# Attention weights turned through DRAM: from two half tiles in whole halves to four in pairs of heads, with new orders on every engine

## The chip, the cores and the metric

The kernel runs on the 8 cores of one Trainium2 chip. Each core computes 1024 of the 8192 tokens and the cores do not talk to each other. The metric is the device time of the slowest core, in microseconds (us). Before the change it is 149.16 us, the median of three runs (148.54 to 149.35).

## The reference, cut to what matters

```python
x = x + attention(layernorm(x), ctx, ctx)      # 16 heads of 32, 128 keys, softmax over the keys
x = x + tanh(((layernorm(x) @ weight) @ aux_weight1) @ aux_weight2 + bias)
```

with x of 4 x 2048 x 512 and a context of 4 x 128 x 512. The attention has projections for queries, keys, values and output, all 512 x 512, with biases. The three matrices of the second line are first multiplied into one, which every core does for itself.

## The kernel before, in words

A core works on 4 tiles of 256 tokens (t = 0 to 3), each two blocks of 128 (s = 0, 1). Every large product is made of three passes over operands split in a high and a low part: high times high, and the two mixed ones. So each weight is loaded, its high part cast (steps `hi`, L296) and its low part subtracted (`lo`, L301). A product of 128 x 512 by 512 x 512 is 12 matmuls of 512 columns; one of the queries (`Q`) is 12 of 256.

The setup is: fold 0 (`WH`, `W.0`: 48 matmuls, L656), the product w1 w0 accumulated chunk by chunk as the loads arrive; fold 1 (`W.1`: 48 matmuls, L649), its product with w2, into the weight `wf`; the keys (`K`, then turned in `KT`) and the values (`V`). `HOLD` is a matmul on ones that computes nothing; `WARM_UP` counts those at the start. The high part of fold 0 is cast by ScalarE (`fhi.0`, L479), the low part by VectorE (`flo.0`, L539).

A tile then goes: TensorE turns the normalised x (`XT`), multiplies the queries (`Q`), and makes the scores of eight heads at a time (`S`, L746; a half tile is eight heads' worth in four units, n = 0 to 3 or 4 to 7). For each unit VectorE takes maxima (`max`, L554), ScalarE makes four exponentials (`exp`, L491), VectorE the reciprocal (`rec`), GpSimd the normalisation (`norm`, L465). The product with the values (`X`, L774) needs the probabilities turned. This is done in one of two ways. Either TensorE turns a unit with four transposes (`T`, L757) and ScalarE or VectorE copies it out of PSUM (`copy`, L392). Or the half tile goes through DRAM: VectorE turns blocks of 32 x 32 in place (`tp`, L618), four DMAs write 32 partitions each to DRAM (L430), and one DMA reads everything back with the blocks in their new places (L434). In the kernel before, two of the eight half tiles take the second way: the first halves of tiles 1 and 2, as `move.1.0` and `move.2.0`.

After `X` come `chi` and `clo` (the split of the attention's output, L499, L563), `O` (output projection), `res` and `ystat` (residual and statistics), `yrstd`, `ynorm`, `Z` (transpose), `zhi`, `zlo`, `F` (12 matmuls with `wf`), `arg`, `tanh`, `res2` and `store`.

The order of everything is written by hand: one list for each engine in `ORDER`, and `LOADS` for the input DMAs. The SyncE queue issues all loads, moves and stores one after another, and an engine that waits holds back everything behind it in its list. The four PSUM banks outside the scores are handed out in turn along TensorE's list, so a step also waits until the step four places earlier has been read.

## Time and profile before

| what | value |
|---|---|
| median of three runs | 149.16 us |
| the profiled execution | 149.24 us |
| its slowest core, first to last instruction | 147.4 us |
| outside that span | 1.8 us |
| TensorE busy | 137.5 us, 93% |
| VectorE, ScalarE, GpSimd busy | 75%, 61%, 51% |
| bytes moved by DMA | 17.24 MB |

The span is that of the slowest of 8 cores (145.2 to 147.4 us). A share near 100% means that an engine has little idle time; where the others are lower it says nothing on which wait ends last in a given stretch. The timeline is read for that. Several views list single instructions with a start and a length; matmuls are pipelined, so the length of a group of them is longer than the distance to the next group's start.

### The profile page before, as it was taken

What the parts mean: (1) busy time and instruction counts of PE and PEld (TensorE: products, weight loads), DVE (VectorE), ACT (ScalarE), POOL (GpSimd) and SP (SyncE); (2) the same over time, 40 slices, a digit from 0 to 9 for tenths busy, and PEclk for the clock granted to TensorE, in tenths of its full rate; (3) what the DMA queues carried; (4) which work ended last, traced back from release to release, by engine and by line L of the source; (5) the groups of instructions that cost most, each with busy time, mean ns of one, the idle gap of its engine ahead of it and who ended that gap; (6) DMA issues with size and microseconds to landing.
All of it is one profiled execution on the core that took longest, in us unless ns stands there. A gap on an engine that the chain in (4) does not pass through costs nothing.

```text
span 147.4 us, 3172 instructions; the slowest of 8 cores (145.2 to 147.4 us)
## 1 busy us (share of the span) xinstructions
PE 137.5 (93%) x1094; PEld 115.4 (78%) x1094; DVE 110.0 (75%) x230; ACT 90.3 (61%) x342; POOL 75.9 (51%) x77
## 2 busy tenths in 40 slices
PE   7889997999999799999999999999999999999960
PEld 7767885888999689885887979888878885888860
DVE  0529999689859687698979859889669886667560
ACT  3033663471549999898965993969889756012430
POOL 1653303501995899673057560438699990071330
PEclk9999999999999999999999999999999999999999
DMA  5999999999200000001928004927010012000215
GB/s 146 188 319 310 312 332 353 318 263 292 93 4 2 0 4 0 2 4 28 197 67 282 2 0 130 196 54 269 4 71 0 0 71 76 0 0 0 76 71 142
DMA packets 8223, 17.24 MB, mean 117 GB/s; under 512 B 1040, under 2 KB 1296, under 8 KB 7952
## 3 DMA queue, kind: packets, MB, share of 16 engines
q1 hardware_dynamic: 8208, 17.05, 40.0%
q8 instruction: 9, 0.15, 0.4%
q14 instruction: 6, 0.05, 0.1%
HBM read 12.85 MB, written 4.19 MB: 116 GB/s over the span
## 4 chain that ended last, share of the span: by engine, by line
PE 62%; ACT 9%; DMA 8%; DVE 7%; SPq 6%; POOL 3%; issue 2%; DVEq 0%; ACTq 0%
PE ps L649 46%; DMA w_raw<-in_w 8%; ACT probs L491 7%; PE ps L757 6%; SPq L414 5%; PE ps L774 4%; PE ps L746 4%; PE ps L671 2%; POOL probs L465 2%; DVE neg_max L554 2%; POOL w_lo L301 1%; DVE ctx_o L563 1%; DVE xn_t L569 1%; ACT q L512 0%; DVE probs L618 0%
## 5 line engine op out<-in xcount | busy, mean ns | idle before, releaser
L491 ACT ACTIVATE probs<-ps,neg_max 128x128 f32<-128x128 f32 x128 | 45.0, 401 | 5.4 <-DVE neg_max L554 5.4
L465 POOL TENSOR_TENSOR probs<-probs,rden 128x512 f32<-128x512 f32 x32 | 32.8, 1045 | 15.0 <-DVE rden L559 15.0
L491 ACT ACTIVATION_READ_ACCUMULATOR probs<-ps,neg_max 128x1 f32 x128 | 30.9, 241 | 0.0
L554 DVE TENSOR_REDUCE neg_max<-ps 128x4 f32<-128x512 f32 x32 | 20.3, 676 | 3.1 <-PE ps L746 3.1
L649 PE MATMUL ps<-xn_t,wq_hi 128*128 128x256 f32 x128 | 19.4, 284 | 0.1
L649 PE MATMUL ps<-wo_hi,ctx_o 128*128 128x512 f32 x64 | 17.1, 396 | 0.4 <-ACT ctx_o L499 0.2
L649 PEld LDWEIGHTS ps<-xn_t,wq_hi 128*128 128x128 f32 x128 | 16.5, 188 | 0.6 <-DVE probs_t L392 0.3
L649 PEld LDWEIGHTS ps<-wo_hi,ctx_o 128*128 128x128 f32 x64 | 11.6, 188 | 3.0 <-issue 0.8
L459 POOL TENSOR_TENSOR rstd<-ve,minus_half 128x1 f32<-128x1 f32 x8 | 5.0, 633 | 17.3 <-DVE ve L612 17.3
L757 PE MATMUL ps<-ident,probs 128*128 128x128 f32 x96 | 12.4, 274 | 0.2 <-POOL probs L465 0.2
L757 PEld LDWEIGHTS ps<-ident,probs 128*128 128x128 f32 x96 | 10.8, 141 | 1.3 <-DVE x_sb L601 0.4
L301 POOL TENSOR_TENSOR w_lo<-w_raw,w_hi 128x512 fp32r<-128x512 f32 x5 | 6.4, 1282 | 9.7 <-ACT w_hi L296 6.3
L746 PEld LDWEIGHTS ps<-keys,q 32*128 32x128 f32 x256 | 8.0, 186 | 3.3 <-issue 3.3
L344 POOL TENSOR_TENSOR x_sb<-x_sb,b_o 128x512 f32<-128x512 f32 x8 | 10.5, 1332 | 0.0
L746 PE MATMUL ps<-keys,q 32*128 32x128 f32 x256 | 9.4, 282 | 1.1 <-ACT probs L491 0.9
L649 PE MATMUL ps<-xn_t,wq_lo 128*128 128x256 f32 x64 | 10.1, 278 | 0.0
L512 ACT ACTIVATE q<-ps,b_q 128x256 f32<-128x256 f32 x16 | 7.5, 536 | 2.6 <-PE ps L649 2.6
L356 POOL TENSOR_TENSOR work<-work,x_sb 128x512 f32<-128x512 f32 x4 | 5.1, 1287 | 7.7 <-ACT work L523 7.7
L301 POOL TENSOR_TENSOR wv_lo<-wv_raw,wv_hi 128x512 fp32r<-128x512 f32 x3 | 4.0, 1329 | 9.7 <-DVE wv_hi L296 9.7
L392 ACT COPY probs_t<-ps 128x512 f32<-128x512 f32 x11 | 6.5, 614 | 3.9 <-PE ps L757 3.9
L523 ACT ACTIVATE work<-work 128x512 f32<-128x512 f32 (+1 forms) x9 | 5.3, 584 | 5.9 <-DVE work L582 5.9
L392 DVE COPY probs_t<-ps 128x512 f32<-128x512 f32 x13 | 8.5, 680 | 0.4 <-PE ps L757 0.3
(104 smaller groups left out, 297.9 us busy)
## 6 DMA issues: line engine op xcount, KB each, us to landing
w_raw<-in_w SPq DMA_DIRECT2D x8, 256.0 KB, 8.9
x_sb<-in_x SPq DMA_DIRECT2D x4, 512.0 KB, 11.9
passed<-probs SPq DMA_DIRECT2D x8, 256.0 KB, 5.2
probs_t<-passed SPq DMA_DIRECT2D x2, 1024.0 KB, 5.9
out_y<-work SPq DMA_DIRECT2D x7, 256.0 KB, 2.5
w_raw<-in_w_t SPq DMA_DIRECT2D x4, 256.0 KB, 7.3
wk_raw<-in_wk_t SPq DMA_DIRECT2D x4, 256.0 KB, 8.7
wq_raw<-in_wq_t SPq DMA_DIRECT2D x4, 256.0 KB, 12.3
```

The costliest lines, as they stand in the source:

```text
L301: eng.tensor_tensor(lo[w][:, part], raw[w][:, part], hi[w][:, part].bitcast(F32), ALU.subtract).then_inc(whole_lo[w] if w in WHOLE else w_ ...
L344: eng.tensor_tensor(x_sb[t][:, s], x_sb[t][:, s], b_o[:], ALU.add).then_inc(biased, 1)
L392: copy(dst, bank("T", t, n).rearrange("p (i b k) -> p i b k", i=SLOTS, b=BLOCKS)).then_inc(copied[n], 1)
L414: sp.dma_start(raw[w][:, int(k)], weight_in[w][int(k)]).then_inc(in_w[w][int(k)], 16)
L465: nc.gpsimd.tensor_tensor(unit(t, n), unit(t, n), by_row, ALU.mult).then_inc(norm_done, 1)
L491: last = nc.scalar.activation(unit(t, n)[:, :, i], scores, ACT.Exp, bias=neg_max[:, n, i:i + 1], accum_out=den[:, n, i:i + 1])
L512: nc.scalar.activation(q[t % 2][:, c], bank("Q", t, c)[:, 0:TOK], ACT.Identity, bias=b_q[:, c:c + 1]).then_inc(q_done, 1)
L554: nc.vector.tensor_reduce(neg_max[:, n], by_slot(ps[:, SCORE_BANKS[n % HG]]), AX.X, ALU.max, negate=True).then_inc(max_done, 1)
L649: last = nc.tensor.matmul(dst, lhs(a, k), rhs(b, k), start=(j == 0 and k == 0), stop=(j == len(passes) - 1 and k == C - 1))
L746: last = nc.tensor.matmul(by_slot(ps[:, SCORE_BANKS[h]])[:, i], q[t % 2][rows, CH * half + c, s * P:(s + 1) * P], keys[rows, CH * half + c ...
L757: last = nc.tensor.transpose(by_slot(dst)[:, i], src, ident[:])
L774: last = nc.tensor.matmul(dst[HD * h:HD * (h + 1), c * TOK:(c + 1) * TOK], vals[:, f:f + HD], by_token(probs_t[half][:, :, h], c), start=T ...
```

## The change

Four half tiles, both halves of tiles 1 and 2, now go through DRAM, each as two pairs of heads: `pass` writes a pair (four DMAs), `fetch` reads it back (one DMA), and each pair has its own semaphores and its own place in DRAM. The 32 transposes of the second halves of these tiles and their 8 copies go; 8 in-place turns by VectorE come. The last chunk of fold 0 ends row by row (`fold_row_ready`), so that its casts can start one by one, and the first step of fold 1 and the first block of `O` wait for the high parts one at a time. All the lists and the load order are new: w2 is loaded and fold 1 begins before the keys, and fold 1's last step `W.1.3` comes after the first scores.

```diff
--- before.py
+++ after.py
@@ -42,6 +42,8 @@
 SLOTS = CH * SUB
 UNITS = HALVES * HG
 BLOCK = 32
+PAIR = 2
+PAIRS = UNITS // PAIR
 BLOCKS = P // BLOCK
 EPS = 1e-5
 HI, LO = 0, 1
...
-WARM_UP = 12
+WARM_UP = 10
 
 
 LOADS = """
-w0.0 w1.0 w1.1 wk.3 w0.1 x0 w1.2 w0.2 wk.0 w0.3 w1.3 ctx w2.1 wk.1 w2.3 wk.2 w2.2 w2.0 x1 bk wq.0 wq.3 wq.2 wq.1
-wo.3 wo.0 wv.3 wv.0 x2 wo.2 wv.2 bo bv bq wv.1 bf wo.1 x3
+w1.0 w0.0 w0.1 w1.1 x0 w0.2 w1.2 w0.3 w1.3 w2.1 w2.3 w2.2 w2.0 ctx wk.0 wq.0 wk.2 wq.3 wq.2 wq.1 wk.1 bq wk.3 wv.1 wv.3
+x1 bk wv.0 wo.3 wv.2 x2 bv bf wo.2 wo.1 bo wo.0 x3
 """
 ORDER = {
...
     "sync": """
-        move.1.0 store.0.0 move.2.0 store.0.1 store.1.0 store.1.1 store.2.0 store.2.1 store.3.0 store.3.1 store.3.2
-""",
+        pass.1.0 pass.1.1 fetch.1.0 fetch.1.1 pass.1.2 pass.1.3 fetch.1.2 fetch.1.3 pass.2.0 pass.2.1 fetch.2.0
+        pass.2.2 store.0.0 fetch.2.1 pass.2.3 fetch.2.2 fetch.2.3 store.0.1 store.1.0 store.1.1 store.2.0 store.2.1
+        store.3.0 store.3.1 store.3.2
+    """,
 }
...
@@ -125,7 +126,7 @@
 
 
 def halves_moved_by_dma():
-    return [(t, half) for name, t, half in steps_of("sync") if name == "move"]
+    return [(t, u // 2) for name, t, u in steps_of("sync") if name == "pass" and u % 2 == 0]
 
 
 def dense_banks():
...
-        turned = [sem(f"turned{half}") for half in range(HALVES)]
+        turned = [sem(f"turned{u}") for u in range(PAIRS)]
         copied = [sem(f"copied{n}") for n in range(UNITS)]
-        moved = [sem(f"moved{half}") for half in range(HALVES)]
-        passed_on = [sem(f"passed_on{half}") for half in range(HALVES)]
-        passed = nc.dram_tensor("passed", [HALVES, BLOCKS, BLOCK, BLOCKS, HG * SLOTS * BLOCK], F32, kind="Internal").ap()
+        moved = [sem(f"moved{u}") for u in range(PAIRS)]
+        passed_on = [sem(f"passed_on{u}") for u in range(PAIRS)]
+        passed = nc.dram_tensor("passed", [PAIRS, BLOCKS, BLOCK, BLOCKS, PAIR * SLOTS * BLOCK], F32, kind="Internal").ap()
 
         xn_hi, xn_lo, q_done = sem("xn_hi"), sem("xn_lo"), sem("q_done")
         ctx_hi, ctx_lo, zn_hi, zn_lo = sem("ctx_hi"), sem("ctx_lo"), sem("zn_hi"), sem("zn_lo")
...
@@ -359,28 +360,30 @@
 
             return ctx_o[part][:, CH * half:CH * (half + 1)].rearrange("p c t -> p (c t)")
 
-        def by_block(half):
-            return probs[:, half].rearrange("p (b h f) -> p b h f", b=BLOCKS, h=HG)
+        def by_block(u):
+            half, pair = divmod(u, HG // PAIR)
+            return probs[:, half].rearrange("p (g b h f) -> p g b h f", g=HG // PAIR, b=BLOCKS, h=PAIR)[:, pair]
 
         def unit(t, n):
 
             half, h = divmod(n, HG)
             if (t, half) in by_dma:
-                return by_block(half)[:, :, h].rearrange("p b (i k) -> p b i k", i=SLOTS)
+                return by_block(n // PAIR)[:, :, n % PAIR].rearrange("p b (i k) -> p b i k", i=SLOTS)
             return probs[:, half].rearrange("p (h i b k) -> p h b i k", h=HG, i=SLOTS, b=BLOCKS)[:, h]
 
         def wait_moved(eng, half, t):
 
-            eng.wait_ge(moved[half], 16 * count_moved(t, half))
+            for u in range(half * HG // PAIR, (half + 1) * HG // PAIR):
+                eng.wait_ge(moved[u], 16 * count_moved(t, half))
 
         def wait_probs_read(eng, t, n):
 
             half = n // HG
             if (t, half) in by_dma:
-                eng.wait_ge(passed_on[half], 16 * BLOCKS * count_moved(t, half))
+                eng.wait_ge(passed_on[n // PAIR], 16 * BLOCKS * count_moved(t, half))
             elif t >= 0:
 
-                last = n if (t + 1, half) not in by_dma else half * HG + HG - 1
+                last = n if (t + 1, half) not in by_dma else n // PAIR * PAIR + PAIR - 1
                 eng.wait_ge(ready["T"], count_transposed(t, last))
 
...
@@ -420,21 +423,25 @@
                 wait(sp, out_done[n], 1, t if n < SUB else 0, 0)
                 sp.dma_start(out[t, :, s, cols], work[:, s, cols]).then_inc(stored[s], 16)
 
-            def move(t, half):
-
-                sp.wait_ge(turned[half], count_moved(t, half))
+            def write_pair(t, u):
+
+                half = u * PAIR // HG
+                sp.wait_ge(turned[u], count_moved(t, half))
                 if count_moved(t, half) > 1:
-                    sp.wait_ge(moved[half], 16 * (count_moved(t, half) - 1))
+                    sp.wait_ge(moved[u], 16 * (count_moved(t, half) - 1))
                 for at in range(BLOCKS):
                     rows = slice(BLOCK * at, BLOCK * (at + 1))
-                    sp.dma_start(passed[half, :, :, at].rearrange("b k f -> k b f"),
-                                 by_block(half)[rows].rearrange("p b h f -> p b (h f)")).then_inc(passed_on[half], 16)
-                sp.wait_ge(passed_on[half], 16 * BLOCKS * count_moved(t, half))
+                    sp.dma_start(passed[u, :, :, at].rearrange("b k f -> k b f"),
+                                 by_block(u)[rows].rearrange("p b h f -> p b (h f)")).then_inc(passed_on[u], 16)
+
+            def read_pair(t, u):
+                half, pair = divmod(u, HG // PAIR)
+                sp.wait_ge(passed_on[u], 16 * BLOCKS * count_moved(t, half))
                 wait(sp, ready["X"], HALVES, t - 1, half)
-                sp.dma_start(probs_t[half][:].rearrange("p b h i k -> p (b h i k)"),
-                             passed[half].rearrange("b k a f -> (b k) (a f)")).then_inc(moved[half], 16)
-
-            run = {"store": store, "move": move}
+                sp.dma_start(probs_t[half][:, pair].rearrange("p b h i k -> p (b h i k)"),
+                             passed[u].rearrange("b k a f -> (b k) (a f)")).then_inc(moved[u], 16)
+
+            run = {"store": store, "pass": write_pair, "fetch": read_pair}
             for name, t, n in steps_of("sync"):
                 run[name](t, n)
...
@@ -475,7 +482,10 @@
         def _(act):
             def fold_high(j, c):
 
-                wait(act, ready["W"], C, j, c if j else C - 1)
+                if j == 0 and c < C - 1:
+                    act.wait_ge(fold_row_ready, c + 1)
+                else:
+                    wait(act, ready["W"], C, j, c)
                 nc.scalar.copy(hi[("w01", "wf")[j]][:, c], bank("W", j, c)).then_inc(fold_hi, 1)
 
             def scale_keys(*_):
@@ -614,10 +624,10 @@
             def turn(t, n):
 
                 wait(dve, norm_done, UNITS, t, n)
-                half, h = divmod(n, HG)
-                last = nc.vector.transpose(by_block(half)[:, :, h], by_block(half)[:, :, h])
-                if n % HG == HG - 1:
-                    last.then_inc(turned[n // HG], 1)
+                block = by_block(n // PAIR)[:, :, n % PAIR]
+                last = nc.vector.transpose(block, block)
+                if n % PAIR == PAIR - 1:
+                    last.then_inc(turned[n // PAIR], 1)
 
             run = {"flo": fold_low, "kbias": bias_keys, "vals": bias_values, "max": maxima,
                    "rec": reciprocals, "clo": context_low, "xlo": xn_t_low, "zlo": zn_t_low,
@@ -639,13 +649,15 @@
             for _ in range(WARM_UP):
                 hold()
 
-            def product(dst, lhs, rhs, passes=RHS_LOW_LAST, wait_low=None):
+            def product(dst, lhs, rhs, passes=RHS_LOW_LAST, wait_low=None, wait_high=None):
 
 
                 for j, (a, b) in enumerate(passes):
                     if wait_low and j == len(passes) - 1:
                         wait_low()
                     for k in range(C):
+                        if wait_high and j == 0:
+                            wait_high(k)
                         last = nc.tensor.matmul(dst, lhs(a, k), rhs(b, k), start=(j == 0 and k == 0),
...
@@ -693,11 +705,14 @@
                 wait_weight("wv")
                 return product(dst, weight("ctx"), weight("wv"))
 
+            def fold_rows(k, rows, passes):
+                return chunk_product(bank("W", 0, rows), weight_cols("w1", rows), weight("w0"), k, passes)
+
             def fold_chunk(k, passes):
 
                 for halves in passes:
                     for rows in range(C):
-                        last = chunk_product(bank("W", 0, rows), weight_cols("w1", rows), weight("w0"), k, (halves,))
+                        last = fold_rows(k, rows, (halves,))
                 return last
 
             def fold_high_halves(_, k):
@@ -709,12 +724,19 @@
                 if j == 0:
                     pe.wait_ge(w_lo["w0"][c], 1)
                     pe.wait_ge(w_lo["w1"][c], 1)
-                    return fold_chunk(c, RHS_LOW_LAST[1:])
+                    if c < C - 1:
+                        return fold_chunk(c, RHS_LOW_LAST[1:])
+
+                    for rows in range(C):
+                        last = fold_rows(c, rows, RHS_LOW_LAST[1:])
+                        if rows < C - 1:
+                            last.then_inc(fold_row_ready, 1)
+                    return last
 
                 dst = dense_bank("W", 1, c)
-                pe.wait_ge(fold_hi, C)
                 wait_weight("w2")
-                return product(dst, weight_cols("w01", c), weight("w2"), LHS_LOW_LAST, lambda: pe.wait_ge(fold_lo, C))
+                return product(dst, weight_cols("w01", c), weight("w2"), LHS_LOW_LAST, lambda: pe.wait_ge(fold_lo, C),
+                               lambda k: pe.wait_ge(fold_hi, k + 1) if c == 0 else None)
 
             def transpose_xn(t, s):
...
@@ -772,17 +795,17 @@
             def project(t, s):
                 dst = dense_bank("O", t, s)
-                wait(pe, ctx_hi, HALVES, t, HALVES - 1)
                 if t == 0:
                     wait_weight("wo")
                 return product(dst, lambda half, k: ctx_o[half][:, k, s * P:(s + 1) * P], weight("wo"), LHS_LOW_LAST,
-                               lambda: wait(pe, ctx_lo, HALVES, t, HALVES - 1))
+                               lambda: wait(pe, ctx_lo, HALVES, t, HALVES - 1),
+                               lambda k: wait(pe, ctx_hi, HALVES, t, k // CH) if s == 0 and k % CH == 0 else None)
 
             def transpose_zn(t, s):
                 dst = dense_bank("Z", t, s)
```

TensorE around fold 1, before: the transposes of x (L671), the keys (`wk`) and then fold 1 (`w2` by `w01`).

```order
L656 MATMUL ps<-w0_lo,w1_hi 128x512 x4
L671 MATMUL ps<-ident,xn 128x128 x8
L656 MATMUL ps<-wk_hi,ctx_t_hi 128x512
L656 MATMUL ps<-wk_hi,ctx_t_lo 128x512
L656 MATMUL ps<-wk_lo,ctx_t_hi 128x512
...
L649 MATMUL ps<-w2_hi,w01_hi 128x512 x4
L649 MATMUL ps<-w2_lo,w01_hi 128x512 x4
```

The same place in the changed kernel.

```order
L668 MATMUL ps<-w0_hi,w1_lo 128x512
L668 MATMUL ps<-w0_lo,w1_hi 128x512
L683 MATMUL ps<-ident,xn 128x128 x4
L661 MATMUL ps<-w2_hi,w01_hi 128x512 x4
L661 MATMUL ps<-w2_lo,w01_hi 128x512 x4
L661 MATMUL ps<-w2_hi,w01_lo 128x512 x4
...
L683 MATMUL ps<-ident,xn 128x128 x4
L668 MATMUL ps<-wk_hi,ctx_t_hi 128x512
```

Fold 1 has moved ahead of the keys, with one transpose of x ahead of it, and the last matmuls of fold 0 alternate by row.

TensorE around the second product with the values of tile 2, before (`probs_t1`; scores L746, transposes of probabilities L757).

```order
L757 MATMUL ps<-ident,probs 128x128 x16
L774 MATMUL ps<-probs_t0,vals 32x256 x8
L774 MATMUL ps<-probs_t1,vals 32x256 x8
L746 MATMUL ps<-keys,q1 128x128 x16
L757 MATMUL ps<-ident,probs 128x128 x4
L649 MATMUL ps<-wo_hi,ctx_o0 128x512 x4
```

The same place in the changed kernel (`probs_t1`).

```order
L779 MATMUL ps<-ident,probs 128x128 x4
L797 MATMUL ps<-probs_t0,vals 32x256 x8
L768 MATMUL ps<-keys,q1 128x128 x16
L779 MATMUL ps<-ident,probs 128x128 x4
L661 MATMUL ps<-wf_hi,zn_t_hi 128x512 x4
L661 MATMUL ps<-wf_lo,zn_t_hi 128x512 x4
L661 MATMUL ps<-wf_hi,zn_t_lo 128x512 x4
L779 MATMUL ps<-ident,probs 128x128 x8
L797 MATMUL ps<-probs_t1,vals 32x256 x8
L779 MATMUL ps<-ident,probs 128x128 x4
L661 MATMUL ps<-wo_hi,ctx_o0 128x512 x4
```

The second product has moved behind the scores of tile 3's second half, three units of transposes of tile 3 and a product `F`.

The SyncE queue behind the loads, before.

```order
L430 DMA passed<-probs 32x4x512 x4
L434 DMA probs_t0<-passed 128x2048
L421 DMA out_y<-work 128x512
L430 DMA passed<-probs 32x4x512 x4
L434 DMA probs_t0<-passed 128x2048
```

The same in the changed kernel.

```order
L434 DMA passed<-probs 32x4x256 x8
L441 DMA probs_t0<-passed 128x1024 x2
L434 DMA passed<-probs 32x4x256 x8
L441 DMA probs_t1<-passed 128x1024 x2
L434 DMA passed<-probs 32x4x256 x8
L441 DMA probs_t0<-passed 128x1024
L434 DMA passed<-probs 32x4x256 x4
L424 DMA out_y<-work 128x512
L441 DMA probs_t0<-passed 128x1024
L434 DMA passed<-probs 32x4x256 x4
L441 DMA probs_t1<-passed 128x1024 x2
```

Ten DMAs of the two moves have become forty of half the size, and one store stands between two of them.

## Rows read from the trace of the kernel before

**Rows 1.** The page: busy us, share, instructions; granted clock in 40 equal slices.

```profile
PE 137.5 (93%) x1094; PEld 115.4 (78%) x1094; DVE 110.0 (75%) x230; ACT 90.3 (61%) x342; POOL 75.9 (51%) x77
...
PEclk9999999999999999999999999999999999999999
```

**Rows 2.** Busy time by stretch: length, busy us (instructions), granted clock, DMA share, GB/s.

```profile
core 4: us, PE busy (x) PEld busy (x) DVE busy (x) ACT busy (x) POOL busy (x), PEclk, DMA share, GB/s
5.77:23.98 18.21, 16.35 (x74) 12.54 (x75) 14.03 (x26) 8.50 (x15) 7.23 (x6) 1.00 1.01 314
23.98:50.83 26.85, 25.92 (x197) 23.45 (x197) 21.64 (x48) 15.32 (x53) 14.23 (x13) 1.00 0.52 158
50.83:142.46 91.63, 90.79 (x800) 75.05 (x800) 70.90 (x151) 64.53 (x274) 51.53 (x51) 1.00 0.23 65
```

**Rows 3.** The chain that ended last: start us, length us, what.

```profile
10.48 11.36 DMA w_raw<-in_w
21.86 0.63 ACT w_hi L296
22.56 1.29 POOL w_lo L301
23.98 11.17 PE ps L649 x48
...
35.59 2.83 PE ps L649 x24
...
58.56 0.44 PE ps L757 x4
...
86.65 1.86 PE ps L774 x32
88.52 1.10 PE ps L746 x32
```

**Rows 4.** Timeline of TensorE: start us, length us, what, [idle before, releaser].

```profile
10.15 1.20 PE L656 MATMUL ps<-w_hi 128*128 128x512 f32 x4 [0.49 <-ACT w_hi L296]
...
50.83 1.17 PE L746 MATMUL ps<-keys,q 32*128 32x128 f32 x32 [0.92 <-ACT probs L491]
```

**Rows 5.** Timeline of VectorE: one cast of the loads.

```profile
16.78 1.21 DVE L296 CAST w_hi<-w_raw 128x512 fp32r<-128x512 f32 x1 [0.22 <-DMA w_raw<-in_w]
```

**Rows 6.** Timeline of ScalarE: first and last of 16 exponentials in one half tile.

```profile
60.89 0.37 ACT L491 ACTIVATE probs<-ps,neg_max 128x128 f32<-128x128 f32 x1 [0.71 <-DVE neg_max L554]
...
66.04 0.45 ACT L491 ACTIVATE probs<-ps,neg_max 128x128 f32<-128x128 f32 x1
```

**Rows 7.** Groups by line and shape: busy us, mean ns, idle before.

```profile
L554 DVE TENSOR_REDUCE neg_max<-ps 128x4 f32<-128x512 f32 x32 | 20.3, 676 | 3.1 <-PE ps L746 3.1
...
L392 DVE COPY probs_t<-ps 128x512 f32<-128x512 f32 x13 | 8.5, 680 | 0.4 <-PE ps L757 0.3
...
L601 DVE TENSOR_TENSOR x_sb<-ps,x_sb 128x512 f32<-128x512 f32 x8 | 5.5, 683 | 1.4 <-PE ps L649 1.4
...
L618 DVE STREAM_TRANSPOSE probs<-probs 128x512 f32<-128x512 f32 x8 | 5.2, 683 | 0.6 <-POOL probs L465 0.6
```

**Rows 8.** Timeline of the SyncE queue: the first half tile sent through DRAM.

```profile
68.68 2.87 SPq L430 DMA_DIRECT2D passed<-probs  x4
75.93 0.34 SPq L434 DMA_DIRECT2D probs_t<-passed  x1
```

**Rows 9.** What the SyncE queue waited for: total us, times, longest us.

```profile
SPq L434 <- DMA passed<-probs: 8.7, 2, 4.4
```

**Rows 10.** The page's DMA issues: KB each, median us from issue to landing.

```profile
passed<-probs SPq DMA_DIRECT2D x8, 256.0 KB, 5.2
probs_t<-passed SPq DMA_DIRECT2D x2, 1024.0 KB, 5.9
out_y<-work SPq DMA_DIRECT2D x7, 256.0 KB, 2.5
```

**Rows 11.** As rows 2, while the half tile of rows 8 is written.

```profile
69.50:75.40 5.90, 5.75 (x26) 4.75 (x27) 5.06 (x11) 5.90 (x34) 0.56 (x1) 1.00 0.87 179
```

100 lines of the change are left out of this document (49 added, 51 removed).

## The prediction

> **What bounds the kernel now.** I read the page's busy times first, then the busy times by stretch, the chain that ended last, and last the timelines at the places where the new order changes who comes first. TensorE is busy 137.5 us of 147.4 and its granted clock is in the top tenth in all 40 slices [rows 1], so it runs at the full level of 2.4 GHz and no slow clock is there to be won back. From the start of the second half of tile 0's scores at 50.83 to the last matmul at 142.46 it is busy 90.79 of 91.63 us [rows 2]. In this stretch only less work for TensorE makes the kernel shorter, as long as the others keep up; VectorE, ScalarE and GpSimd are busy 71, 65 and 52 us in it. Ahead of it the stretches 5.77 to 23.98 and 23.98 to 50.83 have idle time: 1.86 and 0.93 us by the busy times.
>
> The chain gives the pace of TensorE's pieces [rows 3]: 48 matmuls of 512 columns take 11.17 us, so 12 (one fold row, `K`, `O`, `F`) take 2.79; 24 of 256 columns take 2.83, so a `Q` takes 1.41; four transposes 0.44; one `S` 1.10; two `X` 1.86, so one 0.93. Where it loses: the queue of the loads. w2.0 lands at 21.84, ScalarE casts it in 0.63, GpSimd subtracts in 1.29, and fold 1 starts only at 23.98 [rows 3]. By the pieces the first stretch holds 11.17 (fold 0) + 0.88 (`XT`) + 2.79 (`K`) = 14.84 us of 18.21, so 3.4 are lost; in the second 25.7 of 26.85, so 1.1, nearly all of it the 0.92 that `S.0.1` waits for ScalarE's exponentials [rows 4]. That is 4.5 us in front of 50.83.
>
> **Part 1: the transposes that go.** Eight units with four transposes leave TensorE: 8 x 0.44 = 3.5 us [rows 3], all in the stretch without slack. Their 8 copies leave ScalarE and VectorE (0.68 us each on VectorE), and 8 turns of 0.68 come on VectorE [rows 7]. VectorE loses 4 copies and gets 8 turns, 2.7 us more in a stretch in which it is idle for about 20 us: nothing, where the turns are not late for the DMAs (part 3).
>
> **Part 2: the start.** The load order puts w2.0 in the 14th place of chunks of 256 KB (x0 counts two) instead of the 19th. The chunk that held the 14th place was cast as soon as it landed, at 16.78 [rows 5]; by the 314 GB/s of that stretch [rows 2] five places are 4.2 us, which from 21.84 gives 17.6. I take 17.2: with a cast of 0.63 [rows 3] and a subtraction of 0.68 on VectorE the last low part is there at 18.5. TensorE comes there at about the same time. Its first matmul is some 0.2 us later, since VectorE now subtracts w0.0 before it casts w1.0 (5.95 for 5.77). Chunk 1 waited for a cast until 10.15 [rows 4]; its two loads now stand in places 3 and 4 rather than 3 and 5, so it starts about at 9.9. Chunks 2 and 3 follow VectorE's casts and subtractions behind x0's statistics: fold 0 ends at about 18.4, `XT.0.0` at 18.8, and `fhi.0` is by then under way because rows are released one by one; fold 1 starts at 19.0 for 23.98. The keys, queries and `XT.0.1` come behind it. TensorE's work ahead of the new `S.0.1` is 22.34 (folds) + 1.76 (`XT`) + 2.79 + 0.44 + 6 x 1.41 + 1.10 = 36.9 us. From 5.95, with 1.2 us lost in fold 0, 0.2 before fold 1 and 0.3 at changes of shape, that gives 44.6. ScalarE's side of `S.0.1`: from the start of `S.0.0`, 1.10 + 0.68 for a maximum [rows 7], four exponential units of 1.38 (16 in 5.5 us, [rows 6]) and some 1.7 of casts and a bias: 9.0 us, against TensorE's 1.10 + 1.41 + 0.88 + 2.79 + 2.82 = 9.0. So the 0.92 goes, but just so. In the old order `S.0.1` stood behind two more `Q` and two `XT`, 3.7 us: 50.83 - 3.7 - 44.6 = 2.5 us are won. Both ends: none, if loads or casts are as late as before, and 4.5, if nothing waits.
>
> **Part 3: the waits that come.** Four product steps now wait for DRAM. The old trip of a half tile was 2.87 to issue four writes, 4.4 until they had landed, 0.34 and 5.9 for the read [rows 8 to 10]: 13.5 us. A pair has half the bytes. Issuing is four instructions as before, 2.87. What then? While the half tile was written the queue moved 179 GB/s [rows 11], so half a megabyte is 2.9 us, as long as the issuing, and only the last write's own landing is left; a store of 256 KB lands in 2.5 [rows 10]. I take 2.8. The read lies between that 2.5 and 5.9 for 1024 KB; for 512 KB 3.6. A pair's trip is 2.87 + 2.8 + 0.34 + 3.6 = 9.6, with 8.2 and 13.5 as the ends.
>
> The writes move less per us than the loads (314), and each touches 32 partitions only. The Trainium skill (SBUF — State Buffer, Door 1: The DMA port swizzle) says that a range of 32 partitions reaches 8 of the 16 ports and measures 189 GB/s there; the 179 of rows 11 agree. The same page (The DMA setup-cost knee) holds against this change that each transfer has about 2 us that its size does not shorten, so that two small trips cost more than one: an estimate by it is 2.87 + 2.7 + 0.34 + 3.2 = 9.1 us for a pair, no shorter than that, where mere halving of 13.5 would say 6.8.
>
> The room for it: the last pair of tile 1 is turned behind `S.2.0`, five VectorE steps of 0.68 after the scores' end: 1.10 + 3.4 = 4.5 us after their start. TensorE reaches `X.1.1` after 1.10 + 0.44 + 2.79 + 2.82 + 0.44 + 1.41 + 1.10 + 1.41 + 2.79 + 0.93 = 15.2 us. Room 10.7. For the last pair of tile 2, counted from `S.3.0`, the turn ends at about 3.2 (residual, statistics, maximum, turn) and `X.2.1` is reached after 1.10 + 2.79 + 2.79 + 0.44 + 0.44 + 0.93 + 1.10 + 0.44 + 2.79 + 0.88 = 13.7. Room 10.5. With 9.6 both are hidden, with 1 us to spare; at a trip of T they cost (T - 10.7) + (T - 10.5). The queue's 40 DMAs are 8 x 2.87 + 8 x 0.34 = 26 us over some 38, and the one store between them waits for a `res2` that is done before pair 3 is turned. Behind `X.2.1` on ScalarE stand a cast and then three exponential units of tile 3, so a late read there would hold these as well, but no longer than TensorE itself is held.
>
> ScalarE is the next to be late. `S.1.1` needs four exponential units after `S.1.0`: 1.10 + 0.68 + 5.5 + 0.54 = 7.8 us, while TensorE has 1.10 + 2.82 + 6 x 0.44 + 0.93 = 7.5 in between, and changes of shape. I take a wait of 0.6 for it and its like; ends 0 and 2.5. The row waits in `O` and fold 1 are worth 0.1 to 0.3 each and lie in these numbers. Ten instead of twelve warm-up matmuls end before the first weights: nothing, since the clock is full throughout [rows 1]. From the last transpose of tile 3 to the end the lists have the same TensorE pieces, and the last stores the same.
>
> **The sum.** -2.5 - 3.5 + 0.6 = -5.4 us. Against the profiled execution of 149.24 (span 147.4, and 1.8 around it) 143.8; the median stands 0.1 below that execution, so 143.7.
>
> **The rivals.** A: the trip is near its upper end, 12.5 to 13.5. Then 3.8 to 5.8 us are waited at `X.1.1` and `X.2.1` and the time is 147.5 to 149.5, say 148.0. For it: the packets are more and smaller, the read follows the write's completion. Against: half the bytes, and a store's 2.5. B: TensorE's work goes but the order around it costs it: the start gains 0.5 instead of 2.5, or ScalarE holds `S.1.1`, `S.2.0`, `S.2.1` by 0.7 each: 145.8. For it: ScalarE is busy 64.53 of 91.63 us [rows 2] but in long runs of exponentials, and its work shrinks by little. C, on the other side: packets of half the size take as long as whole ones, so a pair's writes take the half tile's 7.3 us, and the two pairs of a half queue behind each other, by 2.9 more: T = 2.87 + 4.4 + 2.9 + 0.34 + 5.9 = 16.4, a loss of 5.7 + 5.9 = 11.6 and a time of 155. It turns slower than before by more than 0.5% from T = 13.7 on. Against it is the 179 GB/s being a rate of bytes. D: the change does what it says but the first trip's wait alone comes, 1.5: 145.2; it lies in the main range.
>
> **How the numbers follow.** Main 0.60, A 0.15 (half of it inside 0.5% of before), B 0.17, C 0.08. This measurement can tell 0.5%, 0.75 us. Faster: 0.60 + 0.17 + 0.08 = 0.85; same 0.07; slower 0.08. Main's own range is 142.0 to 145.5. To leave out no more than 2 in 10 the range reaches over B to the lower part of A: 141.8 to 147.6.
>
> **What would show it.** TensorE: 64 transposes of probabilities and about 4 us less busy; fold 1 starting near 19; `S.0.1` near 44.6 without a wait; the last matmul near 137. The SyncE queue waiting about 2.8 us per pair for its writes and the reads landing in 3.6. No TensorE wait named for a DMA. It is wrong if such a wait of over 1 us stands ahead of `X.1.1` or `X.2.1`, or if fold 1 starts after 21.

## The result and the profile after

The changed kernel took 144.16 us (median of four runs, 143.10 to 146.26) beside 149.24 for the kernel before; the ratio is 0.965, with an interval from 0.955 to 0.974. Run again in a later comparison, beside 149.32, it took 144.26 us (six runs, 143.39 to 145.88), ratio 0.966, from 0.963 to 0.969. Forecast were 143.7 us. (Some executions, 146.26 and 145.88 among them, are slow, some with pairs of cores at a granted clock of 0.84; the ratios leave them out, two of five are left of `coarse`, and `new_start`, which has such pairs in all six, is read from the twelve cores of dies without them.)

The page of the changed kernel, slowest core, first the busy times and the slices, then the DMA issues (KB each, median us from issue to landing):

```profile
PE 134.6 (95%) x1058; PEld 112.2 (79%) x1058; DVE 111.3 (79%) x233; ACT 89.8 (64%) x341; POOL 75.3 (53%) x75
...
PEclk9999999999999999999999999999999999999998
DMA  5999999999700000037589598699830010100114
...
passed<-probs SPq DMA_DIRECT2D x32, 128.0 KB, 4.1
probs_t<-passed SPq DMA_DIRECT2D x8, 512.0 KB, 5.4
...
out_y<-work SPq DMA_DIRECT2D x7, 256.0 KB, 2.0
```

TensorE is busy 134.6 us where it was 137.5 [rows 1], with 1058 instructions for 1094. The DMA row now shows digits of 5 to 9 in slices 19 to 29, about 64 to 102 us. Its busy times by stretch, cut at the first matmul of fold 0, at fold 1, at `S.0.1` and at the last matmul (columns as in rows 2):

```profile
5.99:19.10 13.11, 12.96 (x58) 10.21 (x58) 9.26 (x19) 6.29 (x12) 3.38 (x3) 1.00 0.98 298
19.10:44.60 25.50, 25.50 (x181) 22.57 (x181) 22.24 (x44) 16.98 (x55) 13.81 (x11) 1.00 0.75 238
44.60:137.50 92.90, 91.51 (x801) 75.04 (x800) 77.46 (x165) 64.18 (x273) 57.30 (x55) 1.00 0.39 109
```

Up to `S.0.1` TensorE is idle for 0.15 us; it was idle for 2.8 [rows 2]. The last part is 92.90 long. It holds 3.7 us of work that stood ahead of `S.0.1` before, so 89.20 stand against 91.63 [rows 2], 2.4 us less. The chain that ended last shows how the start goes (start us, length us, what):

```profile
7.01 9.46 DMA w_raw<-in_w
16.50 0.63 ACT w_hi L297
17.15 1.29 DVE w_lo L302 x2
18.45 0.61 DVE w_lo L549
19.10 8.51 PE ps L661 x36
```

w2.0 lands at 16.48 where it landed at 21.84 [rows 3], and fold 1 starts at 19.10, 4.9 us earlier. And the timeline of TensorE has just four waits of note (start, length, what, [idle before, releaser]):

```profile
5.99 1.54 PE L668 MATMUL ps<-w_hi 128*128 128x512 f32 x4 [0.31 <-DVE w_hi L297]
...
19.10 1.21 PE L661 MATMUL ps<-w_hi 128*128 128x512 f32 x4 [0.15 <-DVE w_lo L549]
...
86.14 1.07 PE L797 MATMUL ps<-probs_t,vals 128*32 128x256 f32 x16 [0.65 <-DMA probs_t<-passed]
...
99.05 1.07 PE L797 MATMUL ps<-probs_t,vals 128*32 128x256 f32 x16 [0.53 <-DMA probs_t<-passed]
```

The first of the DMA waits is `X.1.1`, the second `X.2.0`; `X.2.1` starts at 105.40 without one. Of the eight cores of this execution only this one and core 2 (0.34 us at `X.1.1`) wait there for a DMA. The slowest core thus won 2.5 us up to `S.0.1` (50.83 - 3.7 - 44.60), 2.4 us from there to the last matmul, and 1.1 us behind it (3.80 us from the last matmul to the end of the span, for 4.94). That is 6.1 us, from 149.24 to 143.10 for the two profiled executions; the medians are 5.1 apart. The slowest core is another one before and after; by the means of the eight cores the three parts are 2.0, 3.4 and 0.4 us, and in the later execution that `changed_again` shows 1.8, 2.7 and 0.4.

### The profile page after: what moved, and what is told of

Read it like the earlier page. It is cut to its first block, busy times and chain, and to the rows that moved or that the text cites. A ratio compares the mean times of both kernels' runs of the same rounds, so it can differ in the third digit from the quotient of the medians.

```text
span 141.3 us, 3120 instructions; the slowest of 8 cores (139.8 to 141.3 us)
## 1 busy us (share of the span) xinstructions
PE 134.6 (95%) x1058; PEld 112.2 (79%) x1058; DVE 111.3 (79%) x233; ACT 89.8 (64%) x341; POOL 75.3 (53%) x75
## 4 chain that ended last, share of the span: by engine, by line
PE 64%; DMA 19%; SPq 8%; DVE 4%; issue 1%; ACT 1%; DVEq 0%
PE ps L661 44%; DMA passed<-probs 8%; DMA w_raw<-in_w 7%; PE ps L779 5%; PE ps L768 5%; DMA probs_t<-passed 5%; PE ps L797 4%; PE ps L683 4%; SPq L417 4%; SPq L434 3%; PE ps L668 2%; DVE w_lo L302 1%; DVE neg_max L564 1%; DVE probs L628 1%; SPq L441 0%
## 5 line engine op out<-in xcount | busy, mean ns | idle before, releaser
L472 POOL TENSOR_TENSOR probs<-probs,rden 128x512 f32<-128x512 f32 x32 | 33.9, 1074 | 16.1 <-DVE rden L569 16.0
L501 ACT ACTIVATION_READ_ACCUMULATOR probs<-ps,neg_max 128x1 f32 x128 | 30.1, 235 | 0.0
L661 PE MATMUL ps<-xn_t,wq_hi 128*128 128x256 f32 x128 | 20.8, 288 | 0.0
L661 PEld LDWEIGHTS ps<-xn_t,wq_hi 128*128 128x128 f32 x128 | 17.2, 188 | 1.4 <-ACT q L522 0.4
L297 ACT CAST w_hi<-w_raw 128x512 fp32r<-128x512 f32 x9 | 5.4, 621 | 10.2 <-DMA w_raw<-in_w 5.6
L302 DVE TENSOR_TENSOR w_lo<-w_raw,w_hi 128x512 fp32r<-128x512 f32 x10 | 6.5, 687 | 6.0 <-ACT w_hi L297 6.0
L628 DVE STREAM_TRANSPOSE probs<-probs 128x512 f32<-128x512 f32 x16 | 10.9, 694 | 0.0
L661 PE MATMUL ps<-xn_t,wq_lo 128*128 128x256 f32 x64 | 10.1, 279 | 0.0
L302 POOL TENSOR_TENSOR wk_lo<-wk_raw,wk_hi 128x512 fp32r<-128x512 f32 x2 | 3.1, 1542 | 12.6 <-DVE wk_hi L297 12.6
L797 PE MATMUL ps<-probs_t,vals 128*32 128x256 f32 x128 | 8.4, 384 | 1.2 <-DMA probs_t<-passed 1.2
L779 PE MATMUL ps<-ident,probs 128*128 128x128 f32 x64 | 8.8, 275 | 0.1
L661 PEld LDWEIGHTS ps<-xn_t,wq_lo 128*128 128x128 f32 x64 | 8.6, 188 | 0.0
## 6 DMA issues: line engine op xcount, KB each, us to landing
wq_raw<-in_wq_t SPq DMA_DIRECT2D x4, 256.0 KB, 10.1
```

The costliest lines, as they stand in the source:

```text
L302: eng.tensor_tensor(lo[w][:, part], raw[w][:, part], hi[w][:, part].bitcast(F32), ALU.subtract).then_inc(whole_lo[w] if w in WHOLE else w_ ...
L472: nc.gpsimd.tensor_tensor(unit(t, n), unit(t, n), by_row, ALU.mult).then_inc(norm_done, 1)
L501: last = nc.scalar.activation(unit(t, n)[:, :, i], scores, ACT.Exp, bias=neg_max[:, n, i:i + 1], accum_out=den[:, n, i:i + 1])
L628: last = nc.vector.transpose(block, block)
L661: last = nc.tensor.matmul(dst, lhs(a, k), rhs(b, k), start=(j == 0 and k == 0), stop=(j == len(passes) - 1 and k == C - 1))
L779: last = nc.tensor.transpose(by_slot(dst)[:, i], src, ident[:])
```

## Experiments: is each part worth what it was booked at?

**fewer_transposes: the transposes go, nothing else.** In the kernel before:

```
-                for i in range(SLOTS):
+                for i in range(1 if t in (1, 2) and n >= HG else SLOTS):
```

> The kernel before, in which the eight units that the change takes off TensorE (second halves of tiles 1 and 2) get one transpose instead of four, so three of four slots of them hold old values. Copies, waits and all orders stay. 24 transposes of 0.11 us are 2.64 us. Theory (TensorE sets the pace after 50.8 us, so each microsecond taken from it is won): 2.3 to 2.6 us less than before, 146.3 to 146.6 beside 148.9. Rival (in the old order ScalarE and VectorE come right behind, so that less work for TensorE turns into waits): 1.3 us or less won, with the difference shown as TensorE waits for ScalarE or VectorE.

Measured: 150.22 us, ratio 1.006 [1.004, 1.008]. Nothing is won, a little is lost. First the stretch from `S.0.1` to the last matmul on its slowest core (columns as in rows 2), then the waits of TensorE in it:

```profile
51.16:144.01 92.85, 89.80 (x776) 72.35 (x776) 71.28 (x151) 64.69 (x274) 51.64 (x51) 1.00 0.23 64
```

```profile
78.48 0.30 PE L757 MATMUL ps<-ident,probs 128*128 128x128 f32 x1 [0.52 <-POOL probs L465]
84.98 0.74 PE L649 MATMUL ps<-xn_t,wq_hi 128*128 128x256 f32 x4 [0.16 <-DVE probs_t L392]
98.00 1.17 PE L746 MATMUL ps<-keys,q 32*128 32x128 f32 x32 [0.32 <-ACT probs L491]
106.16 0.66 PE L757 MATMUL ps<-ident,probs 128*128 128x128 f32 x4 [0.51 <-DVE work L582]
121.29 1.53 PE L757 MATMUL ps<-ident,probs 128*128 128x128 f32 x12 [0.92 <-DVE work L582]
```

The stretch is 92.85 long where it was 91.63 [rows 2], with 1.0 us less busy time and 2.2 us more idle time. The five waits are new or, the first, longer by 0.34: 0.34 + 0.16 + 0.32 + 0.51 + 0.92 = 2.25 us. The first four, 1.3 us, stand on all eight cores. Two of the five are for a bank that VectorE has not read yet (the tanh argument, line 582). The first of these, at 106.16, is `T.3.0`: its bank is that of `F.1.0`, and only the three shortened units stand between the two, so TensorE comes too early to find the bank read. The fifth wait has a cause of its own, which VectorE's timeline shows (`ynorm.1.1`, on core 0):

```profile
111.38 1.35 DVE L338 TENSOR_SCALAR work<-x_sb,mv,rstd 128x512 f32<-128x512 f32 x1 [0.72 <-DMA out_y<-work]
```

VectorE waits 0.72 us until a store has left `work`, the instruction then takes 1.35 us, and the tanh argument behind it comes at 120.55, where the kernel before has it at 119.28 and core 4 of this run at 118.98. On six cores this instruction waits 0.5 to 0.8 us and takes 1.3 to 1.6, and all six have the fifth wait; on cores 4 and 7 it waits 0.2 and takes 0.6, and neither has it. So a store was close to the path before this change, too. The rival holds, though the waits are for VectorE, GpSimd and a store as well as for ScalarE: in the old order TensorE's idle time was 0.8 us in 91 not because the others had room, but because the lists were fitted that closely. The transposes of probabilities themselves are busy 10.2 us for 12.4, so 2.2 less; why only 1.0 of it is left in the stretch's busy time stays open.

**start_and_waits: the start and the fine waits.** The changed kernel's code, loads and lists up to `S.0.0`, behind it the lists of the kernel before; the two half tiles that went through DRAM there now go in pairs, so that is in the number as well:

```
-  sync: pass.1.0 pass.1.1 fetch.1.0 fetch.1.1 pass.1.2 pass.1.3 fetch.1.2 fetch.1.3 pass.2.0 pass.2.1 fetch.2.0
+  sync: pass.1.0 pass.1.1 fetch.1.0 fetch.1.1 store.0.0 pass.2.0 pass.2.1 fetch.2.0 fetch.2.1
```

> The changed kernel's loads, start, rows and fine waits, but the later orders and the transposes of the kernel before: only the first halves of tiles 1 and 2 go through DRAM (in pairs), 32 transposes more on TensorE. Theory (the start with fold 1 at 19.1, and four O waits of 0.23 us, are worth 2.5 + 0.9 us; the transposes the other 2.5 to 3.5): 145.5 to 146.3 us, fold 1 at 19.1. Rival (the old order behind the start has its own waits for ScalarE, which the new orders remove): 147 or more, with a TensorE wait for ScalarE between 40 and 60 us. Second rival (the start is worth more than I count, the transposes less): 145 or less.

Measured: 149.58 us, ratio 1.002 [1.000, 1.004]. Nothing is won here either; the rival had named it. Core 1, with an undisturbed start, reaches `S.0.0` at 35.22, 0.2 us ahead of the changed kernel, and then:

```profile
42.51 0.69 PE L662 MATMUL ps<-xn_t,wq_hi 128*128 128x256 f32 x4 [0.87 <-ACT xn_t L516]
...
50.39 1.17 PE L769 MATMUL ps<-keys,q 32*128 32x128 f32 x32 [1.32 <-ACT probs L502]
```

What fold 1 gained is waited for again, 0.87 + 1.32 = 2.2 us for ScalarE, and `S.0.1` stands at 50.39, where the same core of the kernel before had it at 50.40 (the slowest one at 50.83 [rows 4]). The two waits stand on all eight cores.

Three cores (3, 4 and 7) reach `S.0.1` only at 52.0 to 52.7, for another reason. Four matmuls at the start of fold 0, core 1 and then core 4:

```profile
7.39 1.16 PE L669 MATMUL ps<-w_hi,w_lo 128*128 128x512 f32 x4 [0.27 <-POOL w_lo L303]
```

```profile
8.73 2.05 PE L669 MATMUL ps<-w_hi,w_lo 128*128 128x512 f32 x4 [0.70 <-POOL w_lo L303]
```

On core 4 they run at the lower of the two levels of the granted clock, 1.2 for 2.4 GHz. These three cores end 1.4 to 2.1 us behind the others (147.5 to 147.8 us for 145.7 to 146.1) and set the time. Without them nothing would be won either: over all executions the cores with a mean granted clock of 0.99 or more have a median span of 146.5 us, and so have those of the kernel before.

**old_start: the other way round.** Loads, twelve warm-ups and lists of the kernel before up to `S.0.0`, the changed kernel's behind it.

```
-WARM_UP = 10
+WARM_UP = 12
```

> Loads and all steps up to the first scores in the order of the kernel before (keys before fold 1, w2 late, 12 warm-up matmuls); everything behind as in the changed kernel. My theory (the start is worth 2.5 us and is not taken back later): 2.5 us over the changed kernel, 146.6 us, with fold 1 starting near 24 and the first scores' second half near 47. Rival 1 (ScalarE's exponentials set the pace behind the first scores, so an earlier start is lost at the next scores): within 1 us of the changed kernel, 144.2 to 145.2. Rival 2 (the late orders only fit the new start): 148 or more, with TensorE waiting at S.1.1, S.2.0 or for DRAM.

Measured: 150.58 us, ratio 1.011 [1.006, 1.017], so slower than the kernel before, as the second rival had it, but the wait came at `S.0.1`, on all eight cores, and not where that rival looked for it. The new lists want ScalarE's exponentials of tile 0 early, and with the old start they aren't there:

```profile
10.35 1.19 PE L669 MATMUL ps<-w_hi 128*128 128x512 f32 x4 [0.82 <-ACT w_hi L298]
...
49.76 2.09 PE L769 MATMUL ps<-keys,q 32*128 32x128 f32 x32 [3.90 <-ACT probs L502]
```

```profile
PEclk9999999999999559999999999999999999999998
```

The wait of 3.90 us has an aftermath: in the two slices behind it, 48 to 56 us, the granted clock is at the lower of its two levels, 1.2 for 2.4 GHz, and the same 32 matmuls of `S.0.1` that take 1.17 us elsewhere take 2.09.

**new_start** gives the kernel before the new start and loads, but keeps the coarse waits.

> The kernel before with the changed kernel's loads and order up to the first scores (10 warm-up matmuls); its code, its two half tiles through DRAM and its later order are kept. My theory (the parts add): 2.5 us under the kernel before less about 0.5 for the coarse waits, 146.7 to 147.2 us, with S.0.1 near 48.5. Rival 1 (ScalarE takes the start back): 148.5 to 149.3. Rival 2 (the start carries nearly all of the gain and the transposes little): 145.

Measured: 165.42 us, which can't be compared. The twelve cores named with the result have a median span of 147.8 us, those of the kernel before beside it 146.1, so nothing is won here either and some 1.7 us are lost. Core 3 of the profiled execution:

```profile
20.86 1.17 PE L648 MATMUL ps<-w_hi 128*128 128x512 f32 x4 [1.75 <-DVE w_lo L538]
...
52.29 1.17 PE L745 MATMUL ps<-keys,q 32*128 32x128 f32 x32 [1.33 <-ACT probs L490]
```

The same wait for ScalarE as in start_and_waits, and 1.75 us ahead of fold 1, which the rows' own semaphore takes away. How large its loss is on all cores stays open.

**two_halves** is the changed kernel with the eight units of the second halves back on TensorE, placed by me between the products (8 steps `T`, 8 copies, no `tp` for them, on SyncE the pairs 2 and 3 gone):

```
+ tensor: Z.0.0 T.1.4 T.1.5 ... F.0.0 T.1.6 T.1.7 ... O.1.1 T.2.4 ... F.0.1 T.2.5 T.2.6 T.2.7
```

> The changed kernel with the second halves of tiles 1 and 2 turned by TensorE again (32 transposes, 8 copies); the first halves still go through DRAM in pairs. My theory (TensorE bound: each removed transpose is 0.11 us, less the waits for DRAM that go): 3.5 us over the changed kernel, less up to 0.5 where X waited for DRAM, so 147.2 to 147.7 us. Rival 1 (the crowded DMA queue and 8 turns cost what the transposes save): 144.5 to 145.5. Rival 2 (ScalarE becomes the bound with the copies back): 149.

Measured: 151.58 us, ratio 1.017 [1.010, 1.024], 7.3 us over the changed kernel. The transposes are 3.5 of these; the rest are waits such as these:

```profile
79.88 0.66 PE L780 MATMUL ps<-ident,probs 128*128 128x128 f32 x4 [0.54 <-ACT q L523]
84.47 0.74 PE L662 MATMUL ps<-xn_t,wq_hi 128*128 128x256 f32 x4 [1.41 <-DVE zn_t_lo L585]
91.39 1.93 PE L798 MATMUL ps<-probs_t,vals 128*32 128x256 f32 x32 [1.58 <-ACT q L523]
```

The three stand on all eight cores. I put them down to where I placed the steps, which no other placing tests; so this run does not price the trip through DRAM.

## Experiments: the fine waits

**coarse** undoes them all in the changed kernel: ScalarE waits for all of fold 0, TensorE for all four high parts ahead of fold 1 and for both halves of the context ahead of each `O`.

```
-                if j == 0 and c < C - 1:
-                    act.wait_ge(fold_row_ready, c + 1)
-                else:
-                    wait(act, ready["W"], C, j, c)
+                wait(act, ready["W"], C, j, c if j else C - 1)
...
+                pe.wait_ge(fold_hi, C)
```

> The changed kernel with the finer waits undone: the casts of fold 0 wait for all four rows, fold 1 waits for all four casts, O waits for both high parts. My theory: fold 1 starts 0.6 to 1.2 us later (four casts in a row of 0.53 start at the end of fold 0 instead of during its last chunk), O's wait 0.1 to 0.3 in tile 0: 0.8 us over the changed kernel, 145.0 us. Rival (the bank that fold 1 needs comes free no earlier anyway): 0.2 us or less, 144.2 us.

Measured: 147.24 and 147.50 us, beside 148.94 for the kernel before, so some 3 us over the changed kernel where 0.8 were expected.

```profile
21.01 1.16 PE L659 MATMUL ps<-w_hi 128*128 128x512 f32 x4 [1.75 <-DVE w_lo L547]
67.32 1.17 PE L659 MATMUL ps<-wo_hi,ctx_o 128*128 128x512 f32 x4 [0.26 <-issue]
89.50 1.16 PE L659 MATMUL ps<-wo_hi,ctx_o 128*128 128x512 f32 x4 [0.23 <-ACT ctx_o L507]
108.04 1.07 PE L788 MATMUL ps<-probs_t,vals 128*32 128x256 f32 x16 [1.31 <-DMA probs_t<-passed]
```

Fold 1 starts 1.9 us later, and four `O` wait 0.20 to 0.26 each (two are shown). Four of the eight cores also wait 0.4 to 1.3 us at `X.2.1` for their read, the slowest one the most.

**o_coarse** undoes only the waits of `O`:

```
                 dst = dense_bank("O", t, s)
+                wait(pe, ctx_hi, HALVES, t, HALVES - 1)
...
```

> The changed kernel, but each output projection O waits for both halves of the context again before its first matmul; fold 0 still releases row by row. Undoing both fine waits gave 147.3 us against 143.2 to 143.4, with fold 1 starting 1.9 us later and four waits of 0.20 to 0.26 us ahead of the O products. Theory (the waits add up by place: what TensorE loses at each O is all it costs): 144.2 to 144.4 us, fold 1 still at 19.1, and the rest of the 3.9 us belongs to the fold rows. Rival (late O products push context, residual and scores into later waits, so O's part is the larger one): 145.5 or more. Second rival (O's waits are covered elsewhere): 143.4 or less.

Measured: 144.88 us, ratio 0.975 [0.972, 0.978] against 0.966: 0.6 to 1.4 us over the changed kernel by medians and by ratios, between the theory's 144.4 and the rival's 145.5. All eight cores have the four waits, 0.9 us together; two cores also wait 0.4 and 0.9 at `X.2.1` for their read. So the waits of `O` are worth about 1 us, and the rows of fold 0 about 2.

## Experiments: the trip through DRAM

**quarter_read** brings back only one block of four of each pair (the rest of the tile keeps old values):

```
-                sp.dma_start(probs_t[half][:, pair].rearrange("p b h i k -> p (b h i k)"),
-                             passed[u].rearrange("b k a f -> (b k) (a f)")).then_inc(moved[u], 16)
+                sp.dma_start(probs_t[half][:, pair, 0].rearrange("p h i k -> p (h i k)"),
+                             passed[u, :, :, 0].rearrange("b k f -> (b k) f")).then_inc(moved[u], 16)
```

> The changed kernel, but each read back from DRAM fetches only one of the four blocks of a pair (128 KB for 512 KB), so the context products of tiles 1 and 2 use old values in the rest of the tile. All writes, waits and steps are as they were. Theory (the slowest core loses 0.65 us at X.1.1 and 0.53 us at X.2.0 to the DMA trip, which is 12.0 us there, half of it the read): with reads that land in 3 us no TensorE wait is named for a DMA and the time is 0.8 to 1.2 us less, 142.2 to 142.6. Rival (those waits only replace others that come right behind, for ScalarE or VectorE): 143.0 to 143.4. This also bounds what a quicker trip could still bring.

Measured: 142.89 us, ratio 0.961 [0.957, 0.964]. The reads land in 2.5 us, on no core does TensorE wait for a DMA or at `Z.1.0`, and behind 60 us seven of the eight show no wait of 0.1 us or more. The changed kernel's full reads thus cost it some 0.8 us by the ratios and 1.4 by the medians, where 0.8 to 1.2 were expected; the intervals of the two ratios overlap, so the sum is not settled, the absence of the waits is. With less to read the store goes through faster as well, so the number holds its part too (it is told below).

```profile
probs_t<-passed SPq DMA_DIRECT2D x8, 128.0 KB, 2.5
```

**sync_order** moves one read in the queue:

```
-        pass.2.0 pass.2.1 fetch.2.0 pass.2.2 store.0.0 fetch.2.1 pass.2.3 fetch.2.2 fetch.2.3
+        pass.2.0 pass.2.1 fetch.2.0 fetch.2.1 pass.2.2 store.0.0 pass.2.3 fetch.2.2 fetch.2.3
```

> The changed kernel with one step of the DMA queue moved: the read of tile 2's second pair of heads stands right behind the read of the first pair, ahead of the write of pair 3 and of the first store. Theory (X.2.0 waits 0.53 us on the slowest core because this read is issued at 92.4, behind four writes and a store): the read is issued near 90, the wait at X.2.0 is gone, the time is 0.3 to 0.5 us less (142.8 to 143.0) and the wait at X.1.1 (0.65) stays. Rival (the read is slow since the DMA engines are full, whatever stands ahead of it): the wait stays, time unchanged. Second rival: the write of pair 3 now comes later, X.2.1 begins to wait by 0.5 us or more, and nothing is gained.

Measured: 146.49 us, ratio 0.984 [0.980, 0.988], 2 us or more slower than the changed kernel. The wait at `X.2.0` is gone on all cores, as the theory said, and yet the time is longer, and not by a wait at `X.2.1`: none of the three answers. The slowest core, TensorE, and then what VectorE waits for there:

```profile
98.97 1.09 PE L684 MATMUL ps<-ident,work 128*128 128x128 f32 x4 [2.05 <-DVE work L340]
```

```profile
98.27 0.55 DVE L340 TENSOR_SCALAR work<-x_sb,mv,rstd 128x512 f32<-128x512 f32 x1 [3.85 <-DMA out_y<-work]
```

This is `Z.1.0`, the transposes of the normalised rows of tile 1. VectorE writes these rows (`ynorm.1.0`) into `work`, and for that the first store of tile 0's result must have left `work`. The store was issued at 91.98, when it had a read of 512 KB and the four writes of pair 2 in front of it, and took 6.2 us. Seven cores of eight lose 0.4 to 2.1 us there. The slowest one pays twice: behind its wait the granted clock is at the lower level for 3.4 us (columns as in rows 2), and the same four transposes take 1.09 us where core 1, which had waited 1.24, has 0.63.

```profile
98.93:102.34 3.41, 3.26 (x20) 2.04 (x24) 3.35 (x8) 2.61 (x10) 3.35 (x4) 0.50 0.76 179
```

**changed_again** is the changed kernel beside the later runs.

> The changed kernel itself, beside the three others on one chip. It had 143.1 to 145.0 us in three runs, ratio 0.9646 with an interval from 0.955 to 0.974, too wide to compare variants that differ by half a microsecond. Expected 143.1 to 143.6; if it comes out near 144.5, the variants with coarse output waits (144.9) or with another DMA order (146.5) cost less than they seemed to.

Measured: 144.26 us, as told above, so nearer to 144.5 than to 143.1. In this execution the slowest core (6) shows the store at work without any edit; SyncE, VectorE and TensorE:

```profile
88.19 1.82 SPq L434 DMA_DIRECT2D passed<-probs  x4
90.05 0.47 SPq L424 DMA_DIRECT2D out_y<-work  x1
90.63 0.88 SPq L441 DMA_DIRECT2D probs_t<-passed  x1
```

```profile
97.94 0.55 DVE L339 TENSOR_SCALAR work<-x_sb,mv,rstd 128x512 f32<-128x512 f32 x1 [2.93 <-DMA out_y<-work]
```

```profile
98.63 0.63 PE L683 MATMUL ps<-ident,work 128*128 128x128 f32 x4 [1.15 <-DVE work L339]
```

That store took 7.8 us, where the median store takes 2.0. GpSimd had the result ready at 88.5 (1.31 us of work from 87.15), so 1.6 us went by in SyncE's list before it was issued. Beside 0.2 to 0.6 us at `T.3.0` the eight cores wait, behind the start: not at all (cores 0 and 1), 0.97 at `X.1.1` (2), 0.21 there and 0.76 at `Z.1.0` (3), 0.16 and 1.06 at `X.2.1` (4, 5), 1.15 and 1.86 at `Z.1.0` (6, 7). With `X.2.0` of the first profile these are four steps, `X.1.1`, `X.2.0`, `X.2.1` and `Z.1.0`, and quarter_read, where all four are gone, points to one cause: the DMA engines are half to fully busy from 64 us on, and what is late there differs from core to core.

**tile3_too** sends the first half of tile 3 through DRAM as well.

```
-  T.3.0 T.3.1 T.3.2 T.3.3, copy.3.0 to copy.3.3
+  vector: tp.3.0 tp.3.1 tp.3.2 tp.3.3
+  sync: fetch.2.3 pass.3.0 pass.3.1 fetch.3.0 fetch.3.1 store.0.1 store.1.0
```

> The changed kernel with the first half of tile 3 sent through DRAM as well, in two pairs (four more units, 16 more transposes of 0.11 us off TensorE, four copies off ScalarE and VectorE, four turns on VectorE), and with the read of tile 2's second pair ahead of the write of its pair 3. Its two trips end some 8 us ahead of X.3.0. Theory (the room ahead of X.2.1 shrinks by the 1.76 us that leave TensorE there, and pair 3 of tile 2 lands only just in time in the changed kernel): 1.76 + 0.5 won, 1 to 1.5 of it waited for at X.2.1: 142.2 to 142.8, with a wait of about 1 us named for a DMA at X.2.1. Rival (reads land earlier than that): 141.1, no such wait. Second rival (more traffic in a full queue delays all reads): 143.3 or more.

Measured: 156.94 us, ratio 1.053 [1.050, 1.056]: a miss by 14 us, by my own order. The second store stood behind the two new trips, and everything that writes `work` waited for it, 8.6 to 10.1 us on the eight cores:

```profile
121.63 1.09 PE L683 MATMUL ps<-ident,work 128*128 128x128 f32 x4 [9.09 <-DVE work L339]
```

Behind it the granted clock is at the lower level as well (0.52 by the mean from 113 to 127 us), which adds to the loss.

**tile3_stores_first** puts each store ahead of the transfers near it, and turns the heads of tile 3 earlier.

```
+  sync: pass.2.1 store.0.0 fetch.2.0 fetch.2.1 pass.2.2 pass.2.3 fetch.2.2 fetch.2.3
+        pass.3.0 store.0.1 pass.3.1 fetch.3.0 fetch.3.1 store.1.0
```

> The changed kernel with the first half of tile 3 through DRAM too (16 transposes of 0.11 us off TensorE), and with each store of a result placed ahead of the reads and writes that are issued near it, since a store queued behind a read was what held VectorE, and TensorE behind it, in the two earlier versions. Theory (the stores explain the 9 us and the 2 us of those versions): no VectorE wait of over 1.5 us named for the DMA of out_y, and no TensorE wait for the normalised rows. What is left is the wait for the last pair of tile 2 at X.2.1, whose room has shrunk by 1.76 us: 0.5 to 1.2 us. Time 0.5 to 1.2 us under the changed kernel beside it. Rival (the added 2 MB fill the queue, so all reads come later): waits for a DMA of 2 us or more at X.2.1 or X.3.0, time not under the changed kernel's. Second rival (the pair's last read is not late): 1.7 us under.

Measured: 146.91 us, ratio 0.980 [0.976, 0.985]: 10 us better than the version before it, 2 us or more worse than the changed kernel. On six cores VectorE waits for no store there, so these were the 9 us. On cores 4 and 7 it still does, which the theory had ruled out, and TensorE waits 1.7 and 1.6 us behind it (core 4):

```profile
110.65 1.54 DVE L339 TENSOR_SCALAR work<-x_sb,mv,rstd 128x512 f32<-128x512 f32 x1 [1.08 <-DMA out_y<-work]
```

The first rival is what is left: seven of eight cores wait at `X.2.1` for the read, 1.1 to 4.2 us. Cores 2, 5 and 3:

```profile
103.21 1.07 PE L797 MATMUL ps<-probs_t,vals 128*32 128x256 f32 x16 [1.36 <-DMA probs_t<-passed]
```

```profile
105.09 1.93 PE L797 MATMUL ps<-probs_t,vals 128*32 128x256 f32 x16 [2.71 <-DMA probs_t<-passed]
```

```profile
107.63 1.93 PE L797 MATMUL ps<-probs_t,vals 128*32 128x256 f32 x16 [4.20 <-DMA probs_t<-passed]
```

Core 2 has a span of 139.2 us at the full clock, under the 139.8 to 141.3 of the first profile of the changed kernel; cores 5 and 3 pay twice, their granted clock is at the lower level behind the wait (1.93 us for the 16 matmuls that take 1.07 on core 2). TensorE comes to `X.2.1` at 101.9 to 103.4 on these cores, for 105.4 in the first profile of the changed kernel, so less room is part of it, as the theory had it; on core 3 the read also lands 2.2 us behind 105.4, and the price was up to three and a half times the expected one. Of the versions that read everything back none beat the changed kernel.

## Why the prediction came out, and which steps missed

The time was forecast within 0.6 us, and that is in part luck: the start came out as worked out, the transposes gave less, and waits that were booked for ScalarE came for the DMA queue instead, at nearly the same size.

**The start (-2.5).** Right for this kernel: fold 0 ends at 18.35 (18.4 forecast), fold 1 starts at 19.10 (19.0), `S.0.1` at 44.60 (44.6) without a wait, and the exponentials are just in time, on no core is one waited for. (The 2.5 us are those of the slowest cores; by the means of the eight cores 2.0.) w2.0 was even earlier, 16.48 for 17.2, but its low part came no sooner, 18.44 for 18.5, since two subtractions stand in VectorE's list. What failed is the sentence that prices the fine waits at 0.1 to 0.3 us each: for `O` that is right (0.20 to 0.26), at fold 1 it was 1.9. The start gain stands on them, and on the new lists behind it.

**The ten warm-ups (0).** The prediction put them at nothing, "since the clock is full throughout". In both profiled executions of the changed kernel that nearly holds: on three of 16 cores the first four matmuls take 1.5 to 1.7 us for 1.16, and none loses more. But in the nine other versions with ten warm-ups 17 of 72 cores spend 3 us or more of fold 0 at the lower level, as core 4 of start_and_waits does, and with twelve (the kernel before, fewer_transposes, old_start) none of 24. In the later comparison 10 of the changed kernel's 48 cores have a mean granted clock under 0.99 and a median span of 142.2 us, the others 140.5; of the kernel before it is none of 152. So the clock takes some 1.7 us from some cores of some executions, and the start is one place where it can fall, a wait such as that of sync_order another. Whether the number of warm-ups does it or the later first weights, no run separates.

**The transposes (-3.5) and the rest (+0.6).** In TensorE's busy time the page shows 2.9 us less, where about 4 were forecast. The sentence that only less work for TensorE makes this stretch shorter, as long as the others keep up, hid the condition: in the old order they don't keep up, and three quarters of the cut were worth nothing (fewer_transposes). Rival B had half of this, and I gave it 0.17 for ScalarE only; the waits that came were for VectorE, GpSimd and a store as well. The two parts are not terms that can be added: the start and the fine waits alone are worth 0, three quarters of the transposes alone 0, the new lists behind the old start cost 1.1%, and all together give 3.4%. The start's term came out because I worked it from where the steps would stand in the new order. The 0.6 for ScalarE at `S.1.1` did not come; it was 0. In its place stand the two DMA waits, 0.65 + 0.53 = 1.18 us, for which the sum had nothing, while three small waits of the old order, 0.55 us together, are gone. So TensorE's idle time in the stretch grew by 0.55 us (1.39 for 0.84), nearly the 0.6, by another mechanism.

**The trip (9.6 us, hidden).** The step that failed is the sizing of the pair's trip. For the last pair of tile 1 SyncE's timeline shows the writes of pairs 2 and 3, then their two reads:

```profile
70.72 5.17 SPq L434 DMA_DIRECT2D passed<-probs  x8
78.67 1.61 SPq L441 DMA_DIRECT2D probs_t<-passed  x2
```

It was turned at 74.13 and issued by 75.89 (1.8 us where I had 2.87), had landed at 79.93, when the second read could go (4.0 for 2.8), and was read at about 86.1, when `X.1.1` started (6.2 for 3.9): 12.0 us. I took a store in an idle queue and the half tile's lone read as neighbours, [rows 8, 10], but now 32 writes and 8 reads follow each other in 40 us. The room was 11.3 us rather than 10.7, so 0.65 us were waited. Nor was 179 GB/s, the rate of rows 11, a bound for the writes: from 76.0 to 77.5 us, when both earlier reads had landed and only writes of pairs 2 and 3 were under way, the core's DMA engines moved 310 (columns as in rows 2).

```profile
76.00:77.50 1.50, 1.50 (x15) 1.50 (x14) 1.42 (x3) 1.50 (x11) 1.32 (x2) 1.00 0.97 310
```

The price (T less room) was the right formula for `X.1.1`; at T = 12.0 it gives 2.8 for both places with the rooms of the prediction, and on this core 0.65 came at the first and nothing at the second. The Trainium skill (SBUF — State Buffer, The DMA setup-cost knee) says that each transfer carries about 2 us that do not shrink with its size. The runs go with it: 128 KB were read in 2.5 us and 512 KB in 5.4, and a line through both leaves about 1.5 us at no bytes; but both lie in a busy queue.

**The place of the second wait.** I expected it at `X.2.1`; it came at `X.2.0`, whose second read is issued at 92.43 behind pair 2's writes and the store, and lands after 6.5 us. On other cores it comes at `X.2.1` or at `Z.1.0`. "No TensorE wait named for a DMA" was wrong on two cores of eight at first, on four later. And core 5 of changed_again waits 1.06 us at `X.2.1`, which is over the 1 us that the prediction had named as a sign of being wrong.

**The store.** I wrote that the one store between the transfers waits for a result that is done in time, and left it at that. This is the step that was missing altogether: not what the store waits for, but who waits for the store. Issued 1.5 to 4.4 us after its result was done and 4.0 to 7.8 us in flight, it held `ynorm.1.0` by 0.7 to 3.7 us on 15 of the 16 cores of the two profiled executions, and `Z.1.0` by 0.8 to 1.9 on three of them. The Trainium skill (SBUF — State Buffer, "Can I just issue two DMAs to hit both halves?") says that all DMAs of a kernel go to the same 16 engines, by default one line per issuing engine. The 7.8 us of a store whose median is 2.0 go with it.

**The end.** The sum had nothing for it; on the profiled cores 1.1 us were won there. Before, cores had 3.8 to 5.0 us from their last matmul to their end, after 3.8 to 4.3; the means are 0.4 us apart, so most of it is where the slowest core happened to stand. It makes the first profile look better than the kernel: -2.5 - 2.4 - 1.1 = -6.0, where the medians show -5.1.

## What to carry to other kernels

A busy time of 99% says that TensorE has no idle time, not that the engines behind it have slack: before booking a cut at its full length, take each later step of the list and ask when its bank, its weights and its operands are released, since a fitted order gives the cut back as many small waits. Where transfers are added to a queue, list everything else that goes through it, the stores too, and for each who reuses its buffer. Price a transfer by one that was measured in as full a queue as it will stand in. And read more than one execution and more than the slowest core: here the place of the waits, and the granted clock at the start, changed from core to core.

## What the runs showed of the hardware

- TensorE's waits of 3.9 us (old_start), 2.7 and 4.2 us (tile3_stores_first) were followed by matmuls at the lower level of the granted clock, 1.9 to 2.1 us for what takes 1.1 to 1.2. Behind waits of 1.4 and 2.0 us in tile3_stores_first they took their usual 1.07, but behind one of 2.05 us in sync_order the clock was at the lower level for 3.4 us. A long wait can so cost more than its length.
- The same kind of store of 256 KB lands in 2.0 us by the median, and the one between four writes and a 512 KB read in 4.0 to 6.4 us on the eight cores of the first profile and in 5.6 to 7.8 in changed_again.
- A write of 128 KB took SyncE 0.44 us to issue by the median (min/median/max in ns below), one of 256 KB in the kernel before 0.56. Four that were issued together took 1.8 us (core 6 of changed_again) to 2.4 (the first profile) for 2.87 [rows 8], so the forecast of the same 2.87 was too high.

```profile
L434 SPq DMA_DIRECT2D passed<-probs x32: 303/436/1856, 61.5 to 95.4; - x32
```
